# Involution with grouped products and sums on TensorE; the first attention's maxima in one even queue

## The chip, the cores and the metric

The kernel runs on one core of a Trainium2 chip. The metric is the device time of one execution in microseconds (us). Engines are named as in the profile: PE (TensorE, matrix products), PEld (its weight loads), DVE (VectorE), ACT (ScalarE), POOL (GpSimd), SP (SyncE, which issues the DMAs). SBUF is the working memory, PSUM the banks that TensorE writes to, here of 128 partitions by 512 floats.

## What is computed

A tower over two images of 64x64 pixels with 64 channels: an involution, a softmax attention with a periodic bias, a mixture of experts, then a second layer (linear attention, grouped-query attention, a second mixture). The change touches the first two.

```
# involution: 9 weights per pixel from a 64 -> 16 -> 9 bottleneck, shared by all channels
y    = relu(batchnorm(conv1_w @ x + conv1_b))            # 16 values per pixel
wdyn = conv2_w @ y + conv2_b                             # 9 taps per pixel
out[c, h, w] = sum_k x[c, h + i_k - 1, w + j_k - 1] * wdyn[k, h, w]

# first attention, 4096 tokens of 64 channels per image, one head
attn   = (Q @ K.T) / 8 + beta_0 cos(2 pi |s-t| / 24) + beta_1 cos(2 pi |s-t| / 720)
out    = softmax(attn) @ V                               # added to H, the residual
```

## The kernel before

The program is a row of stages with a barrier between them: `involution_stage`, a norm, `attention0_stage`, a norm, the first mixture, and so on. Within a stage each engine's instructions are written out in the order in which it executes them, and semaphores (`wait_ge`, `then_inc`) tie the engines together. An engine that waits holds everything queued behind the waiting instruction.

**Involution.** One partition holds one image row h of one half of the channels (2 x 64 partitions); a chunk q is eight channel planes of 512 elements in all, eight chunks. First the tap weights are made. TensorE multiplies 128 input rows (2 images x 64 channels) by `w1` for 512 pixels at a time (L122, eight products). ScalarE applies batch norm and relu into `y`, written twice side by side (L171). TensorE then takes each of 64 image columns of `y` as weights and multiplies by `w2` (L135, 64 products of 18 columns), which puts the image rows on the partitions, and ScalarE copies the taps for eight columns at a time to SBUF (L178). A row of ones, set by two memsets, carries the bias. Two further products (L143) shift the upper and lower taps by one row, since the sums are later shifted as a whole. Only when both are done does VectorE begin.

Then the chunks. VectorE makes the upper and the lower row of taps (three products each), POOL the middle one. Before, VectorE adds two of the upper products itself and hands the third to TensorE, and adds all three lower ones (L231 to L252, nine operations a chunk). TensorE accumulates five tiles a chunk through shift matrices (L152 to L160), ScalarE copies the sum to H (L181).

**First attention.** The queries of an image are worked in eight blocks of 512, so 16 blocks g. The scores are made twice. A cheap pass in bf16 parts (a step `max`: six matmuls at L536, L538 and L540 into the single bank pair `max_ps`, which VectorE reads with the bias added and reduces at L709) gives each query's maximum over 4096 keys; 16 such steps belong to a block. The exact pass (`exp`: matmuls at L566 and L569, 16 units of 256 keys, exponent on ScalarE at L623, row sums on POOL at L658 and L662) subtracts that maximum by three extra rows of the product. `pv` multiplies the exponents with V (L579). While block g's units run, block g+1's maxima are found. `close` (L717, L722, L726 on VectorE) reduces the 16 maxima, negates them and splits them into three bf16 parts; `turn` transposes these on TensorE (L551) and copies them to the rows of the operand `QB_rows` (L735); `out` and `fin` (L591, L592, L740 to L745) finish the block before.

The order of all steps comes from `attention0_steps`, and each engine walks through that list. A pair p of units is the step group `max, exp, exp, max, (max,) pv, pv`; a block has eight. The pairs 1 and 3 have three `max` steps, the pairs 0, 2, 4, 5 and 6 two, and pair 7 none; `close` stands at the end of pair 6, `turn` at the end of pair 7:

```
for i in itertools.islice(ahead, 2 if p in (1, 3) else 1):
    steps.append(("max", g + 1, i))
```

TensorE must not write `max_ps` before VectorE has read the step before (`max_read`); the first unit of a block waits for the copies of the turn (`nm_rows`).

Of the kernel before, what the change touches and what calls it, by code (L numbers as in the profile page):

```python
# [30 lines left out]
TAPS = 9  # L31
NE = 8
# [25 lines left out]
def involution_stage(nc, t, H):  # L58
# [3 lines left out]
    CONV = B * N // B // QB  # L62
    COLS = QB // S
    PAIR = 2 * COLS
    WIDE = B * 3
    with ExitStack() as ctx:
# [6 lines left out]
        w1, w2 = sb("conv1", [B * C, B * CR]), sb("conv2", [B * CR + 1, 3 * WIDE])  # L73
        shifts = sb("shifts", [P, 3, P])
        bn = sb("bn", [B * CR, 8])
        y = sb("bottleneck", [B * CR + 1, S, 2, S])
        taps = sb("taps", [P, 3 * WIDE, S])
        v_sum, v_last, v_all = sb("v_sum", [P, 2, QB]), sb("v_last", [P, 2, QB]), sb("v_all", [P, 2, QB])
# [3 lines left out]
        tap_ps, acc_ps = [ps(f"tap_ps{i}") for i in range(2)], [ps(f"acc_ps{i}") for i in range(2)]  # L82

        bn_in, w1_in, w2_in, shifts_in = sem("bn_in"), sem("w1_in"), sem("w2_in"), sem("shifts_in")
        chan_in, rows_in = [sem(f"chan_in{i}") for i in range(CONV // 2)], [sem(f"rows_in{i}") for i in range(CH)]
        ones_ready, bn_ready = sem("ones_ready"), sem("bn_ready")
        y_mm, y_ready, wt_mm, taps_ready, taps_shifted = (
            sem("y_mm"), sem("y_ready"), sem("wt_mm"), sem("taps_ready"), sem("taps_shifted"))
        v_step, g_step = sem("v_step"), sem("g_step")
        v_sum_ready, v_last_ready, v_all_ready = sem("v_sum_ready"), sem("v_last_ready"), sem("v_all_ready")  # L90
        g_sum_ready, g_last_ready = sem("g_sum_ready"), sem("g_last_ready")
        v_sum_mm, v_last_mm, v_all_mm, g_sum_mm, g_last_mm = (
            sem("v_sum_mm"), sem("v_last_mm"), sem("v_all_mm"), sem("g_sum_mm"), sem("g_last_mm"))
# [5 lines left out]
        with nc.Block() as block:  # L99
            @block.sync  # L100
            def _(sp):
                sp.dma_start(w1[:, :], t["conv1T"]).then_inc(w1_in, 16)
                for i in range(CONV // 2):
                    sp.dma_start(xc[:, i * PAIR:(i + 1) * PAIR, :],
                                 t["x_chan"][:, i * PAIR:(i + 1) * PAIR, :]).then_inc(chan_in[i], 16)
                    if i == 0:
                        sp.dma_start(bn[:, 0:5], t["bn"]).then_inc(bn_in, 16)
                        sp.dma_start(w2[:, :], t["conv2T"]).then_inc(w2_in, 16)
                sp.dma_start(shifts[:, :, :], t["shifts"]).then_inc(shifts_in, 16)
                for q in range(CH):  # L110
                    sp.dma_start(x[:, q, :, :], t["x_rows"][:, q, :, :]).then_inc(rows_in[q], 16)

            @block.tensor
            def _(pe):
                pe.wait_ge(w1_in, 16)
                for n in range(CONV + 1):
                    if n < CONV:
                        if n % 2 == 0:
                            pe.wait_ge(chan_in[n // 2], 16)
                        if n >= 2:  # L120
                            pe.wait_ge(y_ready, n - 1)
                        pe.matmul(y_ps[n % 2][0:B * CR, :], w1[:, :],  # L122
                                  xc[:, n * COLS:(n + 1) * COLS, :].rearrange("c w h -> c (w h)"),
                                  start=True, stop=True).then_inc(y_mm, 1)
                    if n:
                        m = n - 1
                        if m == 0:
                            pe.wait_ge(w2_in, 16)
                            pe.wait_ge(ones_ready, 2)
                        pe.wait_ge(y_ready, m + 1)  # L130
                        if m % 2 == 0 and m >= 4:
                            pe.wait_ge(taps_ready, m // 2 - 1)
# [5 lines left out]
                        if m % 2 == 1:  # L138
                            mm.then_inc(wt_mm, 1)
                pe.wait_ge(shifts_in, 16)  # L140
                pe.wait_ge(taps_ready, CONV // 2)
                for a in range(2):
                    pe.matmul(tap_ps[a][:, 0:WIDE * S], shifts[:, 2 - 2 * a, :],  # L143
                              taps[:, 2 * a * WIDE:(2 * a + 1) * WIDE, :].rearrange("p k w -> p (k w)"),
                              start=True, stop=True).then_inc(taps_shifted, 1)
                for q in range(CH):
# [4 lines left out]
                    pe.wait_ge(v_sum_ready, q + 1)  # L151
                    pe.matmul(acc, shifts[:, 0, :], v_sum[:, k, :], start=True, stop=False).then_inc(v_sum_mm, 1)  # L152
                    pe.wait_ge(v_last_ready, q + 1)
                    pe.matmul(acc, shifts[:, 0, :], v_last[:, k, :], start=False, stop=False).then_inc(v_last_mm, 1)
                    pe.wait_ge(g_sum_ready, q + 1)
                    pe.matmul(acc, shifts[:, 1, :], g_sum[:, k, :], start=False, stop=False).then_inc(g_sum_mm, 1)
                    pe.wait_ge(g_last_ready, q + 1)
                    pe.matmul(acc, shifts[:, 1, :], g_last[:, k, :], start=False, stop=False).then_inc(g_last_mm, 1)
                    pe.wait_ge(v_all_ready, q + 1)
                    pe.matmul(acc, shifts[:, 2, :], v_all[:, k, :], start=False, stop=True).then_inc(v_all_mm, 1)  # L160

            @block.scalar
            def _(act):
# [3 lines left out]
                for n in range(CONV + 2):  # L167
                    if n < CONV:
                        act.wait_ge(y_mm, n + 1)
                        src = y_ps[n % 2][0:B * CR, :].rearrange("c (w h) -> c w h", h=S).unsqueeze(2)  # L170
                        act.activation(y[0:B * CR, n * COLS:(n + 1) * COLS, :, :],  # L171
                                       src.broadcast_to([B * CR, COLS, 2, S]), ACT.Relu, bias=bn[:, 7:8],
                                       scale=bn[:, 6:7]).then_inc(y_ready, 1)
                    if n >= 2 and n % 2 == 1:
                        m = n // 2 - 1
                        act.wait_ge(wt_mm, m + 1)
                        src = wt_ps[m % 2][:, 0:PAIR * 3 * WIDE].rearrange("p (w k) -> p k w", k=3 * WIDE)
                        act.activation(taps[:, :, m * PAIR:(m + 1) * PAIR], src, ACT.Copy).then_inc(taps_ready, 1)  # L178
                for q in range(CH):
                    act.wait_ge(v_all_mm, q + 1)  # L180
# [27 lines left out]
            def _(dve):  # L208
                dve.memset(y[B * CR:B * CR + 1, 0:S // 2, :, :], 1.0).then_inc(ones_ready, 1)
# [10 lines left out]
                dve.wait_ge(taps_shifted, 2)  # L220
                n = 0
                part = [wt_ps[0][:, :], wt_ps[1][:, :]]
                for q in range(CH):
                    k = q % 2
                    src = lambda j: x[:, q, :, j:j + S]
                    tap = lambda a, j: tap_ps[a][:, (3 * image(q) + j) * S:(3 * image(q) + j + 1) * S]\
                        .unsqueeze(1).broadcast_to([P, ROWS, S])
                    dve.wait_ge(rows_in[q], 16)
                    if q:
# [1931 lines left out]
```

## Time and profile before

| | |
|---|---|
| median of three runs | 2810.45 us (2808.51 to 2817.42) |
| the profiled execution | 2807.28 us, its span 2805.5 us |
| busy: PE, DVE, ACT, POOL | 90%, 64%, 45%, 33% |
| involution | 0 to 101 us, granted clock 0.78 |
| norm and the attention's setup | 101 to 197 us |
| attention 0, 16 blocks | 197 to 995 us, granted clock 0.99 |
| all later stages | 995 to 2805 us |

The profile is one execution. Its busy times are sums over the span; where a stage is bound is read from the timeline, in which each row gives start, duration, engine, line, operation, the tiles written and read, their shapes and how many instructions the row merges. In brackets stands the idle time of the engine before the row and what ended it. A float32 product shows as two passes. The granted clock is TensorE's, as a share of 2.4 GHz.

### The profile page before, as it was taken

How to read it: one execution, taken by the hardware profiler on the slowest of the kernel's cores; microseconds unless marked ns; L12 is line 12 of the kernel's file. 1: busy time of each engine (PE TensorE's matmuls, PEld its weight loads, DVE VectorE, ACT ScalarE, POOL GpSimd, SP SyncE). 2: the span in 40 equal slices, each digit the busy share in tenths (PEclk: the TensorE clock that was granted, in tenths of full speed). 3: DMA queues.
4: the chain of work that ended last, by engine and by line, in shares of the span. 5: the costliest groups of instructions: out<-in, count | busy, mean ns of one | idle time of the engine just before them, and what ended most of it. 6: DMA issues, size and time to landing. Idle time of an engine off the chain costs nothing. (4 is left out here: it accounts for less than half of the span.)

```text
span 2805.5 us, 36818 instructions
## 1 busy us (share of the span) xinstructions
PE 2515.8 (90%) x14266; PEld 996.5 (36%) x14266; DVE 1789.3 (64%) x3052; ACT 1275.1 (45%) x1476; POOL 914.4 (33%) x746
## 2 busy tenths in 40 slices
PE   8569999999999959999686899999999998779998
PEld 4223333333333333333364443333333332233332
DVE  3765545555555356665665678998888883058887
ACT  1133333333333435555233576666666666633332
POOL 3337777777777810000046860000000000110000
PEclk6779999999999969999795999999999999969999
DMA  1000000000000010000000000000000000010000
GB/s 65 12 7 1 1 1 1 1 1 1 1 1 1 1 30 1 1 1 1 11 1 10 1 1 1 1 1 1 1 1 1 2 1 1 1 32 8 5 8 12
DMA packets 11807, 15.96 MB, mean 6 GB/s; under 512 B 5204, under 2 KB 9176, under 8 KB 11327
## 3 DMA queue, kind: packets, MB, share of 16 engines
q1 hardware_dynamic: 11634, 13.62, 1.8%
q8 instruction: 113, 1.85, 0.3%
q14 instruction: 60, 0.49, 0.1%
HBM read 11.20 MB, written 2.20 MB: 5 GB/s over the span
## 5 line engine op out<-in xcount | busy, mean ns | idle before, releaser
L1211 DVE TENSOR_REDUCE at_mx<-at_max_ps 128x1 f32<-128x512 f32 (+3 forms) x1152 | 669.9, 640 | 142.2 <-PE at_max_ps L1063 89.3
L1140 ACT ACTIVATE at_probs<-at_exp_ps 128x1024 f32<-128x1024 f32 (+3 forms) x576 | 524.2, 952 | 263.8 <-PE at_exp_ps L1085 203.7
L662 POOL TENSOR_TENSOR at_total<-at_total,at_probs 128x1024 f32<-128x1024 f32 x224 | 528.7, 2360 | 183.1 <-ACT at_probs L623 163.6
L709 DVE CUSTOM_DVE_ANT_0 at_with_bias<-at_max_ps,at_spread 128x1024 bf16<-128x1024 f32 x256 | 313.4, 1224 | 310.3 <-PE at_max_ps L540 309.9
L623 ACT ACTIVATE at_probs<-at_exp_ps 128x1024 f32<-128x1024 f32 x256 | 262.5, 1026 | 512.2 <-PE at_exp_ps L569 505.4
L1063 PE MATMUL at_max_ps<-at_KT,at_QT 96*128 96x512 bf16 (+3 forms) x1152 | 370.3, 371 | 4.2 <-DVE at_mx L1211 3.5
L1085 PE MATMUL at_exp_ps<-at_QT,at_KT 99*128 99x512 bf16 (+3 forms) x1152 | 331.1, 365 | 7.1 <-ACT at_probs L1140 5.0
L1475 PE MATMUL moe_up<-XT,moe_w 64*128 64x512 f32 x1280 | 332.0, 633 | 2.8 <-DVE moe_hidden L1611 2.4
L1618 DVE TENSOR_TENSOR moe_hidden<-moe_hidden,moe_gate_ps 128x1024 f32<-128x1024 f32 (+1 forms) x152 | 253.3, 1666 | 112.0 <-ACT moe_hidden L1556 101.5
L1100 PE MATMUL at_o_ps<-at_probs,at_V 128*32 128x512 f32 (+3 forms) x2304 | 288.0, 572 | 12.2 <-ACT at_probs L1140 12.0
L1183 POOL TENSOR_TENSOR at_heads<-at_heads,at_rec 128x1024 f32<-128x1024 f32 x16 | 30.4, 1902 | 742.3 <-DVE at_rec L1229 742.1
L566 PE MATMUL at_exp_ps<-at_QT,at_KT 64*128 64x512 f32 x1024 | 266.3, 597 | 4.0 <-DVE at_q_rows L735 4.0
L579 PE MATMUL at_o_ps<-at_probs,at_V 128*64 128x512 f32 x1024 | 247.7, 605 | 0.0
L1517 PE MATMUL moe_o_ps<-moe_hidden,moe_w 128*64 128x512 f32 x928 | 234.4, 610 | 1.0 <-DVE moe_hidden L1618 1.0
L1556 ACT ACTIVATE moe_hidden<-moe_up,moe_b 128x1024 f32<-128x1024 f32 x144 | 153.8, 1112 | 132.9 <-PE moe_up L1475 132.9
L1063 PEld LDWEIGHTS at_max_ps<-at_KT,at_QT 96*128 96x128 bf16 x1152 | 109.3, 98 | 267.5 <-DVE at_mx L1211 183.9
L1475 PEld LDWEIGHTS moe_up<-XT,moe_w 64*128 64x128 f32 x1280 | 111.5, 190 | 190.7 <-issue 121.1
L1562 ACT ACTIVATE moe_act_out<-moe_up 128x1024 f32<-128x1024 f32 x88 | 90.2, 1025 | 182.6 <-PE moe_up L1475 182.6
L1085 PEld LDWEIGHTS at_exp_ps<-at_QT,at_KT 99*128 99x128 bf16 x1152 | 100.9, 98 | 185.1 <-ACT at_probs L1140 97.0
L536 PE MATMUL at_max_ps<-at_KH,at_QH 64*128 64x512 bf16 x512 | 99.7, 386 | 57.2 <-DVE at_mx L709 51.2
L1611 DVE TENSOR_TENSOR moe_hidden<-moe_act_out,moe_up 128x1024 f32<-128x1024 f32 x88 | 107.5, 1221 | 45.6 <-ACT moe_act_out L1562 27.6
L1825 POOL TENSOR_TENSOR lin_qd_t<-lin_q_t,lin_q_decay 128x256 f32<-128x256 f32 x16 | 11.7, 728 | 380.0 <-ACT lin_q_t L1787 380.0
(291 smaller groups left out, 2792.2 us busy)
## 6 DMA issues: line engine op xcount, KB each, us to landing
inv_rows<-x_rows_dram SPq DMA_DIRECT2D x8, 264.0 KB, 8.3
inv_chan<-x_chan_dram SPq DMA_DIRECT2D x4, 512.0 KB, 6.7
out_dram<-U SPq DMA_DIRECT2D x16, 128.0 KB, 1.8
moe_w<-moe_w_dram SPq DMA_DIRECT2D x3, 576.0 KB
moe_w<-moe_w_dram SPq DMA_DIRECT2D x2, 704.0 KB
at_QT<-at_nm_turned SPq DMA_DIRECT2D x48, 4.0 KB, 1.7
at_k_exp_rows<-at_k_exp_rows_dram SPq DMA_DIRECT2D x1, 396.0 KB
at_q_rows<-at_bias_part SPq DMA_DIRECT2D x12, 32.0 KB
```

The source lines that it names most:

```text
L566: pe.matmul(exp_ps[n_exp % 2][:, a, :], KT[half(a), im, ks], QT[half(a), im, qs], start=True, stop=False)
L579: mm = pe.matmul(o_ps[half(a), :], V[:, g // NQ, u // SUB * 2 * SUB + a * SUB + u % SUB, :], probs[:, n_pv % PROBS, a, :], start=(u == 0), ...
L623: act.activation(probs[:, n % PROBS, :, :], exp_ps[n % 2][:, :, :], ACT.Exp).then_inc(exp_done, 1)
L662: pool.tensor_tensor(block_sum, block_sum, probs[:, n % PROBS, :, :], ALU.add).then_inc(total_step, 1)
L709: dve.tensor_tensor_reduce(with_bias[:, :], max_ps[:, :, :].rearrange("p a q -> p (a q)"), spread[:, start:start + 1024], 1.0, LOWEST, ALU ...
L1063: mm = pe.matmul(bank[:, 0:keys], QT[0:ROWS, im, q, h, s * P:(s + 1) * P], KT[0:ROWS, im, h // 2, c * QB:c * QB + keys], start=True, stop= ...
L1085: mm = pe.matmul(bank[:, c0:QB], KT[0:ROWS + M_PARTS, im, g, k * P:(k + 1) * P], QT[0:ROWS + M_PARTS, im, q, 2 * g + a, c0:QB], start=True ...
L1100: mm = pe.matmul(o_ps[32 * h:32 * h + 32, c0:QB], V[:, im, i, h // 2, :], probs[:, unit % PROBS, h % 2, c0:QB], start=(i == 0), stop=(i == ...
L1140: act.activation(probs[:, units % PROBS, :, c0:QB], exp_ps[slot % 2][:, :, c0:QB], ACT.Exp, scale=HD ** -0.5).then_inc(slot_done, 1)
L1211: dve.tensor_reduce(mx[:, n % 2, h * SUB + s, c:c + 1], max_ps[maxes % MAX_BUFS][:, 0:keys], AX.X, ALU.max).then_inc(max_read, 1)
L1475: mm = pe.matmul(up[i][:, a, :], w1[half(a), k, i, :], XT[half(a), cols], start=True, stop=True)
L1618: dve.tensor_tensor(tile, tile, gate_ps[:, :, :].unsqueeze(1).broadcast_to([P, TPU, B, QB]), ALU.mult).then_inc(weighted, 1)
```

## The change

The involution's opening: the first convolution makes 256 pixels per product, four products side by side into the four 32-partition strips of one bank, so that `y` fills 128 partitions; the relu then handles 128 x 256 elements in four operations. `w2` becomes a block matrix of 72 columns, so that one tap product serves four image columns (16 products). The bias no longer needs a row of ones in `y`: it lies in an extra row of `taps` and enters through `tap_shifts`, which now makes all three rows of taps, the middle one too, copied by ScalarE for POOL. VectorE waits for the first shift alone. In the chunks VectorE makes an operation less: two sums of two products, and the third product of each row of taps goes to TensorE by itself, which accumulates six tiles.

The first attention: the maxima form one queue over all blocks, two steps ahead of the loop, two in each pair, so that pair 7 holds the first two of the block after next. The turn's two copies go from VectorE to ScalarE. The three casts of `close` become additions of a tile of zeros.

```diff
-    CONV = B * N // B // QB
-    COLS = QB // S
+    CONV = 4
+    COLS = S // CONV // GROUPS
+    PIECE = GROUPS * COLS
...
-                        pe.matmul(y_ps[n % 2][0:B * CR, :], w1[:, :],
-                                  xc[:, n * COLS:(n + 1) * COLS, :].rearrange("c w h -> c (w h)"),
-                                  start=True, stop=True).then_inc(y_mm, 1)
+                        for g in range(GROUPS):
+                            lo = n * PIECE + g * COLS
+                            mm = pe.matmul(y_ps[n % 2][g * B * CR:(g + 1) * B * CR, 0:COLS * S], w1[:, :],
+                                           xc[:, lo:lo + COLS, :].rearrange("c w h -> c (w h)"), start=True, stop=True)
+                        mm.then_inc(y_mm, 1)
...
                         for i in range(COLS):
-                            a = (m % 2) * COLS + i
-                            mm = pe.matmul(wt_ps[m // 2 % 2][:, a * 3 * WIDE:(a + 1) * 3 * WIDE],
-                                           y[:, m * COLS + i, :, :].rearrange("c a h -> c (a h)"), w2[:, :],
-                                           start=True, stop=True)
+                            mm = pe.matmul(wt_ps[m % 2][0:S, i * GROUPS * EACH:(i + 1) * GROUPS * EACH],
+                                           y[:, m * COLS + i, :], w2[:, :], start=True, stop=True)
...
-                for a in range(2):
-                    pe.matmul(tap_ps[a][:, 0:WIDE * S], shifts[:, 2 - 2 * a, :],
-                              taps[:, 2 * a * WIDE:(2 * a + 1) * WIDE, :].rearrange("p k w -> p (k w)"),
+                for i, bank in enumerate((tap_ps[0], mid_ps, tap_ps[1])):
+                    pe.matmul(bank[:, 0:WIDE * S], tap_shifts[:, i, :],
+                              taps[:, i * WIDE:(i + 1) * WIDE, :].rearrange("p k w -> p (k w)"),
                               start=True, stop=True).then_inc(taps_shifted, 1)
...
+                act.wait_ge(taps_shifted, 2)
+                act.activation(mid_taps[:, :, :], mid_ps[:, 0:WIDE * S].rearrange("p (k w) -> p k w", w=S),
+                               ACT.Copy).then_inc(mid_ready, 1)
...
-                dve.tensor_tensor(part[0], part[1], v_tmp[:, 1, :], ALU.add).then_inc(v_step, 1)
-                dve.tensor_tensor(grid(v_tmp[:, 0, :]), src(2), tap(1, 2), ALU.mult).then_inc(v_step, 1)
-                dve.tensor_tensor(v_all[:, k, :], part[0], v_tmp[:, 0, :], ALU.add).then_inc(v_all_ready, 1)
+                    for a in range(2):
+                        if q == 0:
+                            dve.wait_ge(taps_shifted, 1 + 2 * a)
+                        dve.tensor_tensor(grid(v_last[a][:, k, :]), src(2), tap(2), ALU.mult).then_inc(v_last_ready[a], 1)
+                        dve.tensor_tensor(v_sum[a][:, k, :], part[a], v_tmp[:, a, :], ALU.add).then_inc(v_sum_ready[a], 1)
...
+    ahead = iter([("max", g, i) for g in range(1, B * NQ) for i in range(MAX_STEPS)])
+    steps += rest + [("close", 0), ("turn", 0), next(ahead), next(ahead)]
...
+            steps += itertools.islice(ahead, 1)
             steps += [("exp", g, 2 * p), ("exp", g, 2 * p + 1)]
-            for i in itertools.islice(ahead, 2 if p in (1, 3) else 1):
-                steps.append(("max", g + 1, i))
+            steps += itertools.islice(ahead, 1)
...
+                    elif step[0] == "turn":
+                        act.wait_ge(nm_turned, g + 1)
+                            act.activation(QB_rows[rows, j * QB:(j + 1) * QB], turned[rows, 0:QB], ACT.Copy).then_inc(nm_rows, 1)
...
-                            part = dve.tensor_copy(nm_p[:, :, row], nm[:, i, :].unsqueeze(2).broadcast_to([P, SUB, 2]))
+                            part = dve.tensor_tensor(nm_p[:, :, row], nm[:, i, :].unsqueeze(2).broadcast_to([P, SUB, 2]),
+                                                     zero[:, :].unsqueeze(2).broadcast_to([P, SUB, 2]), ALU.add)
```

The order of the instructions moves in three places that matter below. TensorE at the end of the involution's opening and in the first chunk, before (`inv_wt_ps` are the taps, `inv_tap_ps` the shifted ones, `inv_acc_ps` the sum):

```order
L135 MATMUL inv_wt_ps0<-inv_conv2,inv_bottleneck 128x18 x8
L122 MATMUL inv_y_ps1<-inv_chan,inv_conv1 32x512
L135 MATMUL inv_wt_ps1<-inv_conv2,inv_bottleneck 128x18 x16
L143 MATMUL inv_tap_ps0<-inv_taps,inv_shifts 128x384
L143 MATMUL inv_tap_ps1<-inv_taps,inv_shifts 128x384
L152 MATMUL inv_acc_ps0<-inv_v_sum,inv_shifts 128x512
L154 MATMUL inv_acc_ps0<-inv_v_last,inv_shifts 128x512
L156 MATMUL inv_acc_ps0<-inv_g_sum,inv_shifts 128x512
L158 MATMUL inv_acc_ps0<-inv_g_last,inv_shifts 128x512
L160 MATMUL inv_acc_ps0<-inv_v_all,inv_shifts 128x512
```

The same place after the change:

```order
L129 MATMUL inv_y_ps1<-inv_chan,inv_conv1 32x256 x4
L140 MATMUL inv_wt_ps0<-inv_conv2,inv_bottleneck 64x72 x4
L140 MATMUL inv_wt_ps1<-inv_conv2,inv_bottleneck 64x72 x4
L146 MATMUL inv_tap_ps0<-inv_taps,inv_tap_shifts 128x384
L146 MATMUL inv_y_ps0<-inv_taps,inv_tap_shifts 128x384
L146 MATMUL inv_tap_ps1<-inv_taps,inv_tap_shifts 128x384
L155 MATMUL inv_acc_ps0<-inv_v_last0,inv_shifts 128x512
L157 MATMUL inv_acc_ps0<-inv_v_sum0,inv_shifts 128x512
L159 MATMUL inv_acc_ps0<-inv_g_last,inv_shifts 128x512
L161 MATMUL inv_acc_ps0<-inv_g_sum,inv_shifts 128x512
L163 MATMUL inv_acc_ps0<-inv_v_last1,inv_shifts 128x512
L165 MATMUL inv_acc_ps0<-inv_v_sum1,inv_shifts 128x512
```

The last eight columns' 16 tap products have become eight of 72 columns for 32 image columns, there are three shifts, and a chunk is six products long, the third product of a row of taps ahead of the sum of the other two.

TensorE around pair 7 of a block, before: the last value products of pair 6, pair 7, the turn (L551), and the first steps of the next block:

```order
L579 MATMUL at0_o_ps<-at0_probs,at0_V 64x512 x4
L566 MATMUL at0_exp_ps0<-at0_QT,at0_KT 128x512 x2
L569 MATMUL at0_exp_ps0<-at0_q_rows,at0_k_exp_rows 128x512 x2
L566 MATMUL at0_exp_ps1<-at0_QT,at0_KT 128x512 x2
L569 MATMUL at0_exp_ps1<-at0_q_rows,at0_k_exp_rows 128x512 x2
L579 MATMUL at0_o_ps<-at0_probs,at0_V 64x512 x4
L551 MATMUL at0_fin_ps<-identb,at0_nm_parts 99x128 x4
L536 MATMUL at0_max_ps<-at0_KH,at0_QH 128x512 x2
L538 MATMUL at0_max_ps<-at0_KH,at0_QL 128x512 x2
L540 MATMUL at0_max_ps<-at0_KL,at0_QH 128x512 x2
L566 MATMUL at0_exp_ps0<-at0_QT,at0_KT 128x512 x2
```

After (pair 7 and the turn, now L544):

```order
L529 MATMUL at0_max_ps<-at0_KH,at0_QH 128x512 x2
L531 MATMUL at0_max_ps<-at0_KH,at0_QL 128x512 x2
L533 MATMUL at0_max_ps<-at0_KL,at0_QH 128x512 x2
L559 MATMUL at0_exp_ps0<-at0_QT,at0_KT 128x512 x2
L562 MATMUL at0_exp_ps0<-at0_q_rows,at0_k_exp_rows 128x512 x2
L559 MATMUL at0_exp_ps1<-at0_QT,at0_KT 128x512 x2
L562 MATMUL at0_exp_ps1<-at0_q_rows,at0_k_exp_rows 128x512 x2
L529 MATMUL at0_max_ps<-at0_KH,at0_QH 128x512 x2
L531 MATMUL at0_max_ps<-at0_KH,at0_QL 128x512 x2
L533 MATMUL at0_max_ps<-at0_KL,at0_QH 128x512 x2
L572 MATMUL at0_o_ps<-at0_probs,at0_V 64x512 x4
L544 MATMUL at0_fin_ps<-identb,at0_nm_parts 99x128 x4
```

Pair 7 has gained two maxima, one ahead of the exponents and one between them and the value products.

VectorE at the same place, before: the last maximum of pair 6, the chain of `close`, the copies of the turn, the next block's first maximum (L709 is the reading of a maximum, in two rows):

```order
L709 ISA at0_mx 128x1
L717 TENSOR_REDUCE at0_nm<-at0_mx 128x4
L722 CAST at0_nm_parts<-at0_nm 128x4x2
L726 TENSOR_TENSOR at0_nm<-at0_nm,at0_nm_parts 128x4
L722 CAST at0_nm_parts<-at0_nm 128x4x2
L726 TENSOR_TENSOR at0_nm<-at0_nm,at0_nm_parts 128x4
L722 CAST at0_nm_parts<-at0_nm 128x4x2
L735 COPY at0_q_rows<-at0_fin_ps 3x512 x2
L709 ISA at0_with_bias,at0_mx<-at0_max_ps,at0_spread 128x1024
```

After:

```order
L711 ISA at0_mx 128x1
L719 TENSOR_REDUCE at0_nm<-at0_mx 128x4
L724 TENSOR_TENSOR at0_nm_parts<-at0_nm,at0_zero 128x4x2
L729 TENSOR_TENSOR at0_nm<-at0_nm,at0_nm_parts 128x4
L724 TENSOR_TENSOR at0_nm_parts<-at0_nm,at0_zero 128x4x2
L729 TENSOR_TENSOR at0_nm<-at0_nm,at0_nm_parts 128x4
L724 TENSOR_TENSOR at0_nm_parts<-at0_nm,at0_zero 128x4x2
L711 ISA at0_with_bias,at0_mx<-at0_max_ps,at0_spread 128x1024
```

The maximum behind the chain is now one of pair 7, and the copies of the turn have left this queue.

## Rows read from the trace of the kernel before

**Rows 1.** Busy time by stretch: us, PE, PEld, DVE, ACT, POOL, PEclk, DMA share, GB/s

```profile
8.00:13.00 5.00, 4.29 (x9) 1.31 (x9) 1.29 (x6) 2.06 (x3) 0.00 (x0) 1.00 0.92 291
...
60.00:70.00 10.00, 10.00 (x24) 4.25 (x23) 9.65 (x16) 1.20 (x2) 9.82 (x9) 0.97 0.00 0
```

**Rows 2.** Timeline of the involution's opening: start, us, engine, line, operation, [idle before]

```profile
8.71 3.59 PE L122 MATMUL inv_y_ps<-inv_chan,inv_conv 128*32 128x512 f32 x4 [8.71 <-DMA inv_chan<-x_chan_dram]
...
19.97 3.60 PE L135 MATMUL inv_wt_ps<-inv_conv,inv_bottleneck 33*128 33x18 f32 x16
...
21.18 0.39 ACT L178 ACTIVATE inv_taps<-inv_wt_ps 128x288 f32<-128x288 f32 x1
...
52.00 0.70 DVE L231 TENSOR_TENSOR inv_wt_ps<-inv_rows,inv_tap_ps 128x512 f32<-128x512 f32 x1 [42.19 <-PE inv_tap_ps L143]
```

**Rows 3.** Timeline of the involution's chunks

```profile
49.00 1.19 POOL L196 TENSOR_TENSOR inv_g_sum<-inv_rows,inv_taps 128x512 f32<-128x512 f32 x1 [41.30 <-ACT inv_taps L178]
...
54.54 2.08 PE L152 MATMUL inv_acc_ps<-inv_v_sum,inv_shifts 128*128 128x512 f32 x2 [2.58 <-DVE inv_v_sum L240]
...
57.83 0.70 DVE L231 TENSOR_TENSOR inv_wt_ps<-inv_rows,inv_tap_ps 128x512 f32<-128x512 f32 x1
...
61.95 1.02 PE L152 MATMUL inv_acc_ps<-inv_v_sum,inv_shifts 128*128 128x512 f32 x2
...
62.81 1.02 PE L154 MATMUL inv_acc_ps<-inv_v_last,inv_shifts 128*128 128x512 f32 x2
...
100.00 0.60 ACT L181 ACTIVATE H<-inv_acc_ps 128x512 f32<-128x512 f32 x1 [5.23 <-PE inv_acc_ps L160]
```

**Rows 4.** Timeline of the attention's setup: four 64x64 products at a time

```profile
140.14 3.69 PE L507 MATMUL at_exp_ps<-XT,at_wqkv 64*64 64x512 f32 x16
```

**Rows 5.** Timeline of TensorE in block 6 of attention 0

```profile
516.99 0.39 PE L536 MATMUL at_max_ps<-at_KH,at_QH 64*128 64x512 bf16 x2
...
521.94 0.39 PE L536 MATMUL at_max_ps<-at_KH,at_QH 64*128 64x512 bf16 x2 [1.33 <-DVE at_mx L709]
...
524.56 0.39 PE L536 MATMUL at_max_ps<-at_KH,at_QH 64*128 64x512 bf16 x2
...
527.38 0.38 PE L536 MATMUL at_max_ps<-at_KH,at_QH 64*128 64x512 bf16 x2
...
529.99 0.39 PE L536 MATMUL at_max_ps<-at_KH,at_QH 64*128 64x512 bf16 x2
...
540.84 1.13 PE L566 MATMUL at_exp_ps<-at_QT,at_KT 64*128 64x512 f32 x4
...
545.92 0.43 PE L551 MATMUL at_fin_ps<-identb,at_nm_parts 128*99 128x128 bf16 x4 [0.80 <-DVE at_nm_parts L722]
...
547.32 1.13 PE L566 MATMUL at_exp_ps<-at_QT,at_KT 64*128 64x512 f32 x4 [0.21 <-DVE at_q_rows L735]
```

**Rows 6.** Timeline of VectorE at the same place

```profile
540.42 0.17 DVE L717 TENSOR_REDUCE at_nm<-at_mx 128x4 f32<-128x16 f32 x1
...
541.10 2.27 DVE L722 CAST at_nm_parts<-at_nm 128x8 bf16<-128x8 f32 x1
...
543.60 2.27 DVE L722 CAST at_nm_parts<-at_nm 128x8 bf16<-128x8 f32 x1
```

**Rows 7.** Timeline of POOL and of ScalarE at the same place

```profile
538.46 9.87 POOL L662 TENSOR_TENSOR at_total<-at_total,at_probs 128x1024 f32<-128x1024 f32 x4 [0.56 <-ACT at_probs L623]
...
542.22 2.10 ACT L623 ACTIVATE at_probs<-at_exp_ps 128x1024 f32<-128x1024 f32 x2 [2.77 <-PE at_exp_ps L569]
```

**Rows 8.** Line L726 as a whole (ns min/median/max), and its long operation with POOL's

```profile
L726 DVE TENSOR_TENSOR at_nm<-at_nm,at_nm_parts x32: 165/166/2325, 196.7 to 944.2; 128x4 f32<-128x4 f32 x32
...
391.92 2.33 DVE L726 TENSOR_TENSOR at_nm<-at_nm,at_nm_parts 128x4 f32<-128x4 f32 x1
...
391.87 4.86 POOL L662 TENSOR_TENSOR at_total<-at_total,at_probs 128x1024 f32<-128x1024 f32 x2 [0.45 <-POOL at_total L662]
```

**Rows 9.** The transposes of all 16 turns, four each (first and last start)

```profile
L551 PE MATMUL at_fin_ps<-identb,at_nm_parts x64: 219/219/345, 197.5 to 946.9; 128*99 128x128 bf16 x64
```

More of the change, by code:

```diff
@@ L31 @@
 TAPS = 9
+GROUPS = 4
 NE = 8
@@ L190, in _ @@
                     k = q % 2
-                    tap = lambda j: taps[:, WIDE + 3 * image(q) + j:WIDE + 3 * image(q) + j + 1, :].broadcast_to([P, ROWS, S])
+                    tap = lambda j: mid_taps[:, 3 * image(q) + j:3 * image(q) + j + 1, :].broadcast_to([P, ROWS, S])
                     src = lambda j: x[:, q, :, j:j + S]
@@ L630, in _ @@
                         act.activation(sums[:, :], o_ps[:, :], ACT.Copy).then_inc(o_copied, 1)
+                    elif step[0] == "turn":
+                        g = step[1]
+                        j = g % NQ
+                        act.wait_ge(nm_turned, g + 1)
+                        act.wait_ge(q_rows_in, 16 * 2 * len(QUERY_PARTS))
+                        for a in range(2):
+                            rows = slice(a * C + MAX_ROW, a * C + MAX_ROW + 3)
+                            act.activation(QB_rows[rows, j * QB:(j + 1) * QB], turned[rows, 0:QB], ACT.Copy).then_inc(nm_rows, 1)
                     if step[0] in "kqv":
@@ L728, in _ @@
                         part.then_inc(nm_ready, 1)
-                    elif step[0] == "turn":
-                        g = step[1]
-                        j = g % NQ
-                        dve.wait_ge(nm_turned, g + 1)
-                        for a in range(2):
-                            rows = slice(a * C + MAX_ROW, a * C + MAX_ROW + 3)
-                            dve.tensor_copy(QB_rows[rows, j * QB:(j + 1) * QB], turned[rows, 0:QB]).then_inc(nm_rows, 1)
                     elif step[0] == "fin":
@@ L1987, in image_blocks, with tap_rows, tap_bias_row @@
     return out.reshape(B * C, B * CR)
[L1990 to L1996 removed]
+def tap_rows(w):
+    out = np.zeros((GROUPS, B, CR, GROUPS, 3, B, 3), np.float32)
+    for g in range(GROUPS):
+        for im in range(B):
+            out[g, im, :, g, :, im, :] = w.T.reshape(CR, 3, 3)
+    return out.reshape(P, -1)
+def tap_bias_row(b):
+    out = np.zeros((3, B, 3, S), np.float32)
+    out[:, :, :, :] = b.reshape(3, 1, 3, 1)
+    return out.reshape(1, -1, S)
 def row_shifts():
@@ L2005, in row_shifts, with tap_shifts @@
             if 0 <= k < P and k // S == p // S:
+                out[k, i, p] = 1.0
+    return out
+def tap_shifts():
+    out = np.zeros((S + 1, 3, P), np.float32)
+    out[S] = 1.0
+    for i in range(3):
+        for p in range(P):
+            k = p % S - i + 1
+            if 0 <= k < S:
                 out[k, i, p] = 1.0
```

155 lines of the change are left out of this document (68 added, 87 removed).

## The prediction

> **What bounds the kernel now.** I read the busy table and the 40 slices of the page first: PE is busy 90% of the span, so gaps of PE are what can be won, and PE's slices are full except at the start and at a few stage borders. Then the timeline of the two stages that the diff touches; the others are not edited, and I let them shift as they are.
>
> The involution opens with a stretch in which PE runs small products and everybody waits: VectorE's first multiplication starts at 52.00 [rows 2]. From there VectorE sets the pace: its nine operations a chunk bring the next chunk's first at 57.83, so 5.83 us a chunk, eight chunks, and the last copy ends at 100.60 [rows 3]. TensorE's clock is at 1.2 GHz for most of it: a pass of 512 columns takes 0.86 us (four in 3.59), and the second product of the accumulation starts at 62.81, 0.86 after the first, which is two passes at 2.4 GHz [rows 2, 3]. The granted clock is 0.97 over 60 to 70 us [rows 1], and TensorE's dense products began at 54.54 [rows 3]: until about 60 they ran at the low level.
>
> In attention 0 a block of 512 queries takes (946.9 - 197.5) / 15 = 49.96 us from turn to turn [rows 9]. I call a block's eight pairs of units p0 to p7. A pair with two maxima takes 5.43 us (524.56 to 529.99), one with three 7.57 (516.99 to 524.56): TensorE stands before the third until VectorE has read the single bank of the second (the row at 521.94) [rows 5]. So a third maximum costs 2.14, of which 0.66 is its own matmuls (below) and 1.5 waiting. p7 has no maximum; there VectorE makes the negated maximum in three parts. That chain starts at 540.42 and its last cast ends at 545.87: two casts of 8 columns take 2.27 us each, and both stand until an addition on POOL is over (four additions from 538.46, 2.47 apart) [rows 6, 7]. TensorE turns the parts at 545.92 and begins the next block's exponents at 547.32, 6.48 after p7's start [rows 5].
>
> **Involution, the opening: -28.4.** The image pieces of 512 KB come at 291 GB/s [rows 1], 1.8 us each: 8.7, 10.5, 12.3, 14.1. The 16 first-convolution products (256 columns) go four at a time to four 32-wide column strips. One after another at the low clock that is 4 x 2 x 0.43 = 3.4 us a piece; side by side 0.86. The nearest row has 16 passes of 512 columns in 3.69 us on four 64x64 quarters at granted clock 0.5, where 0.86 each would be 13.8 [rows 4]: they run side by side, so I take 1.1 with weight loads. The tap products go from 64 to 16; a pass of them took 3.60 / 16 = 0.225 us and was about as long as its weight load, so I price 72 columns the same: 8 x 0.225 = 1.8 us a piece (0.9 at 2.4 GHz) [rows 2]. PE's queue is then: convolution 8.7 to 9.8 and 10.5 to 11.6, taps to 13.4, convolution to 14.5, taps to 16.3, convolution to 17.4, taps to 19.2 and 21.0. ScalarE's work (0.39 for a 128x288 copy [rows 2], 0.2 to hear of it) is beside it but for the last, to 21.6. The first tap shift, 384 of 512 columns in two passes, is 1.3; the middle shift and its new copy are POOL's wait alone, 1.8 later. VectorE starts at about 23.6 instead of 52.0. The second shift is no longer awaited, the two memsets go, and the DMAs for the new matrices (some 140 KB) lie ahead of the rows but half a microsecond long.
>
> **Involution, the chunks: -1.7.** VectorE has eight operations of 0.6 instead of nine with two stalls: 4.8. POOL's four of 1.19 stay [rows 3]. TensorE gets six products instead of five: 6 x 0.86 = 5.16 at 2.4 GHz, which becomes the pace. It starts at 25.6. I give it the same 6 us at the low level as before, which do 3.5 products; the other 44.5 take 38.3, so 69.9, and 0.8 for the last copy: 70.7 against 100.6. The whole stage: -30. Bounds: a clock at 2.4 GHz throughout, -38; strips one after another (+8), or the low level lasting through two more chunks (+5.2 each), -12.
>
> **Attention 0.** Two three-maximum pairs a block become two-maximum pairs: -2 x 2.14 = -4.28. p7 receives two maxima, and the question is what VectorE is doing then. Its queue after p6 is the closing chain, and p7's first maximum stands behind it, p7's second behind that on TensorE, and behind this the value products and the turn.
>
> The chain's three casts become additions of a zero tile, which have two SBUF inputs. The trace has such an operation in the same chain, L726: 165 / 166 / 2325 ns [rows 8]. The short ones begin in the pause between two POOL additions. The long one began at 391.92, 0.05 us after POOL's addition at 391.87, and took 2.33, POOL's whole operation [rows 8]. So I charge the addition the same wait as the cast. That does not double here: with a maximum ahead of them p7's exponents come 0.66 later, ScalarE's first ends at 542.22 + 0.66 + 1.03 = 543.9 instead of 543.25 [rows 7], and POOL's third addition cannot start before. The second part still waits to 543.37; the third is free, and the chain ends at 543.8.
>
> The Trainium skill (SBUF — State Buffer, "Who interferes with whom") says that a VectorE instruction with two SBUF inputs contends with a GpSimd instruction that reads SBUF, as copies in a two-port mode do. This speaks against the exchange of the casts, and the long row agrees; were only the casts held, the second rival would be the forecast.
>
> Now TensorE in p7, on the clock of [rows 5 to 7]: maximum and exponents 540.84 + 2.82 = 543.66 (524.56 to 527.38 in rows 5); its second maximum waits until VectorE has read the first, 543.8 + 1.3 = 545.1; that maximum and the value products take 5.43 - 2.82 = 2.61, to 547.7. The turn follows without waiting. Its two copies go to ScalarE, idle there; nearest is its 128x512 copy, 0.60 [rows 3], so with overlap 1.15 against about 0.9 on VectorE: exponents 1.40 + 0.3 after the turn, 549.4, so 8.6 instead of 6.48: +2.1. Bounds for the two copies: no change and +0.6.
>
> Per block: -4.28 + 2.1 = -2.2. That holds for blocks 1 to 13: -28.4. Block 14 has no maxima in p7: -4.0. In block 0 two maxima stand ahead of the loop with nothing between them: 2.14 each at 2.4 GHz, 2.8 at 1.2, and the late clock adds about 1.5; so +7 + 2.1 - 4.3 = +4.8. The last turn +0.3. One block before was 0.9 shorter than the rest and may not be again. Sum: -26.4. The five matmul kinds of a pair stay as they are, and POOL's 4.9 us a pair fits into 5.43.
>
> **Sum.** The profiled execution took 2807.3 (span 2805.5 and 1.8 around it): 2807.3 - 30 - 26.4 = 2750.9. The median of the runs shown is 3.2 above the profiled one; I say 2752.
>
> **Rivals.** Second: the zero additions do not wait. Then the chain is over by 541.7, p7 costs 5.43, and a block 46.3: 13 x -3.75, block 14 -4.6, block 0 +3, the rest +1.2, together -49; 2728 with the involution. For it: the median of L726's 32 operations is short. Against: where those stood. Chance 0.2.
>
> Third: the third part waits too, because POOL is ahead of what I reckon. Chain to 545.9, and the gain of a block is eaten: attention +2, time 2780. For it: this is the chain of today. Against: the exponents' 0.66; only 0.3 us of slack. Chance 0.1.
>
> Fourth, slower: every one of the five additions in the chain waits out its own POOL operation. The chain then lasts until POOL has nothing left, about 550; TensorE waits 7.8 us before p7's second maximum, a block costs +4.1, block 0 +11 and attention +65, time 2844. It decides from a chain that ends after 548.4 on, the fourth wait. Against: an operation that follows a wait at once finds the pause, which is why L726's median is 166 [rows 8]. Chance 0.03. That the edit does nothing is not open: the order shows both moves.
>
> **How the numbers follow.** Forecast 0.64, second 0.2, third 0.1, slower 0.03, the rest an involution that gains 12. The range 2722 to 2778 takes in the second with an opening some 6 us faster and the first with a stage that gains 12 only, and leaves out the third and fourth. Runs of this kernel can't tell less than about 0.3%, 8 us, from no change. Slower is the fourth case, 0.03; within 0.3% would be the third together with the slowest opening and more, 0.03; faster the others, 0.94.
>
> **What would show it.** The involution's last copy at about 71 us, VectorE's first multiplication at 22 to 25, TensorE without gaps from chunk 1 on with 5.16 a chunk. In attention 0, no wait before a maximum in p1 and p3; one of about 1.5 us before p7's second maximum; one long addition of a zero per block and not two; turns 47.8 apart. If turns lie 46.3 or 50 apart, my step on the wait was wrong; if VectorE starts after 30, the strips or the clock.

## The result and the profile after

The changed kernel takes 2746.85 us (median of four runs, 2745.41 to 2754.88), the kernel before 2811.79 beside it: ratio 0.9779, 95% interval 0.9765 to 0.9793. The forecast was 2752. The profiled execution is the longest of the four (2754.88, span 2753.2); what sets it apart is told below.

By stages the profile loses and gains against before as follows. The involution's last copy ends at 65.48 instead of 100.60 (-35.1; forecast -30). Norm and setup keep their length: the first turn is at 162.9 instead of 197.5. Attention 0 takes 768.6 us from its first turn to its last product instead of 797.5 (-28.9; forecast -26.4).

The involution's opening and first chunks, a timeline as in [rows 2, 3]:

```profile
8.69 1.08 PE L129 MATMUL inv_y_ps<-inv_chan,inv_conv 128*32 128x256 f32 x8 [8.69 <-DMA inv_chan<-x_chan_dram]
...
12.26 1.08 PE L129 MATMUL inv_y_ps<-inv_chan,inv_conv 128*32 128x256 f32 x8 [2.49 <-DMA inv_chan<-x_chan_dram]
13.27 1.22 PE L140 MATMUL inv_wt_ps<-inv_conv,inv_bottleneck 128*64 128x72 f32 x8
...
16.46 0.64 PE L129 MATMUL inv_y_ps<-inv_chan,inv_conv 128*32 128x256 f32 x8
...
20.08 0.69 DVE L239 TENSOR_TENSOR inv_wt_ps<-inv_rows,inv_tap_ps 128x512 f32<-128x512 f32 x1 [10.22 <-PE inv_tap_ps L146]
...
22.01 1.12 PE L155 MATMUL inv_acc_ps<-inv_v_last,inv_shifts 128*128 128x512 f32 x2 [0.76 <-DVE inv_v_last L244]
...
24.72 1.13 PE L159 MATMUL inv_acc_ps<-inv_g_last,inv_shifts 128*128 128x512 f32 x2 [0.72 <-POOL inv_g_last L209]
```

VectorE starts at 20.08 instead of 52.00. The same eight convolution passes take 1.08 us at 12.26 and 0.64 at 16.46: between them TensorE has gone from 1.2 to 2.4 GHz, and it stays there (two passes of 512 columns then take 1.02). TensorE's last waits in the chunks are those of chunk 0, on VectorE and on POOL; from then on a chunk is 5.15 us (the last copies):

```profile
59.73 0.60 ACT L189 ACTIVATE H<-inv_acc_ps 128x512 f32<-128x512 f32 x1 [4.55 <-PE inv_acc_ps L165]
64.88 0.60 ACT L189 ACTIVATE H<-inv_acc_ps 128x512 f32<-128x512 f32 x1 [4.55 <-PE inv_acc_ps L165]
```

TensorE in p7 of a block of attention 0, to be laid beside [rows 5]:

```profile
495.65 0.39 PE L529 MATMUL at_max_ps<-at_KH,at_QH 64*128 64x512 bf16 x2
...
498.24 0.38 PE L562 MATMUL at_exp_ps<-at_q_rows,at_k_exp_rows 35*128 35x512 bf16 x2
499.78 0.39 PE L529 MATMUL at_max_ps<-at_KH,at_QH 64*128 64x512 bf16 x2 [1.15 <-DVE at_mx L711]
...
502.40 0.43 PE L544 MATMUL at_fin_ps<-identb,at_nm_parts 128*99 128x128 bf16 x4
...
504.12 1.13 PE L559 MATMUL at_exp_ps<-at_QT,at_KT 64*128 64x512 f32 x4 [0.54 <-ACT at_q_rows L631]
```

VectorE, POOL and ScalarE there, to be laid beside [rows 6, 7]:

```profile
495.23 0.17 DVE L719 TENSOR_REDUCE at_nm<-at_mx 128x4 f32<-128x16 f32 x1
495.43 0.25 DVE L724 TENSOR_TENSOR at_nm_parts<-at_nm,at_zero 128x8 bf16<-128x8 f32 x1
495.72 0.17 DVE L729 TENSOR_TENSOR at_nm<-at_nm,at_nm_parts 128x4 f32<-128x4 f32 x1
495.78 2.35 POOL L664 TENSOR_TENSOR at_total<-at_total,at_probs 128x1024 f32<-128x1024 f32 x1
495.92 2.26 DVE L724 TENSOR_TENSOR at_nm_parts<-at_nm,at_zero 128x8 bf16<-128x8 f32 x1
...
498.41 0.19 DVE L724 TENSOR_TENSOR at_nm_parts<-at_nm,at_zero 128x8 bf16<-128x8 f32 x1
498.50 1.22 DVE L711 CUSTOM_DVE_ANT_0 at_with_bias<-at_max_ps,at_spread 128x1024 bf16<-128x1024 f32 x1
498.69 4.85 POOL L664 TENSOR_TENSOR at_total<-at_total,at_probs 128x1024 f32<-128x1024 f32 x2 [0.56 <-ACT at_probs L616]
...
502.86 1.20 ACT L631 ACTIVATE at_q_rows<-at_fin_ps 3x512 bf16<-3x512 bf16 x2 [3.17 <-PE at_fin_ps L544]
```

The second part starts 0.14 after a POOL addition and lasts until that is over; the third finds POOL idle. In blocks 2 and 3 the long operation is a subtraction (2.19 and 2.31 us) and no part. The last chain, in block 14, whose p7 holds no maximum, is the control: there POOL's four additions follow each other without the pause, and two parts wait, as in [rows 6]:

```profile
875.44 9.86 POOL L664 TENSOR_TENSOR at_total<-at_total,at_probs 128x1024 f32<-128x1024 f32 x4 [0.56 <-ACT at_probs L616]
...
878.09 2.27 DVE L724 TENSOR_TENSOR at_nm_parts<-at_nm,at_zero 128x8 bf16<-128x8 f32 x1
...
880.59 2.27 DVE L724 TENSOR_TENSOR at_nm_parts<-at_nm,at_zero 128x8 bf16<-128x8 f32 x1
```

In a steady block TensorE waits for the maximum behind the chain (1.15), and once more for the copies of the turn (0.54): these are the only two gaps of such a block. The transposes of all 16 turns, to be laid beside [rows 9]:

```profile
L544 PE MATMUL at_fin_ps<-identb,at_nm_parts x64: 219/219/346, 162.9 to 883.1; 128*99 128x128 bf16 x64
```

The turns lie 52.5 apart in block 0, 47.77 in most, 46.12 in block 14. Before, they lay 50.09 apart in most blocks and 48.7 and 49.23 in two.

Where the profiled run lost 8 us again: the first mixture begins 63.2 us earlier than before (961.7 against 1024.9), the stage behind it only 55.7 earlier; the last mixture adds 3. Its first 25 us, after (first row) and before (second), with the granted clock behind the five busy times:

```profile
962.00:987.00 25.00, 25.00 (x160) 18.25 (x158) 11.44 (x36) 10.27 (x14) 3.73 (x2) 0.53 0.01 1
```

```profile
1025.00:1050.00 25.00, 24.64 (x184) 14.25 (x184) 13.27 (x37) 15.02 (x18) 3.89 (x2) 0.76 0.01 3
```

That stage ran longer at 1.2 GHz in this execution (granted 0.53 against 0.76 over these 25 us). The other three executions took 2745.4 to 2747.3, which agrees with that being this one's alone, but they have no trace, so it is not shown.

### The profile page after: what moved, and what is told of

Its sections match the earlier page's. It is cut to its first block and busy times, and to the rows that moved or that the text cites. A ratio compares the mean times of both kernels' runs of the same rounds, so it can differ in the third digit from the quotient of the medians.

```text
span 2753.2 us, 36691 instructions
## 1 busy us (share of the span) xinstructions
PE 2494.4 (91%) x14204; PEld 985.1 (36%) x14204; DVE 1735.8 (63%) x3011; ACT 1286.6 (47%) x1505; POOL 911.1 (33%) x746
## 5 line engine op out<-in xcount | busy, mean ns | idle before, releaser
L1821 POOL TENSOR_TENSOR lin_qd_t<-lin_q_t,lin_q_decay 128x256 f32<-128x256 f32 x16 | 11.7, 729 | 388.0 <-ACT lin_q_t L1783 388.0
```

## The experiments

Ratios are to the kernel before; the whole change has 0.9779.

**The parts alone.** One kernel has the new involution with the old attention, one the reverse.

> The involution's part of the change alone; the attention as before. In the profile of the whole change the last copy of the involution ended at 65.5 us instead of 100.6. Theory (the two parts are independent and add up): last copy at 65 to 66 us, turns of attention 0 50.0 us apart as before, time 2812 - 35 = 2777 (2772 to 2782). Rival (part of the 35 us comes back in the stages behind, by another phase of TensorE's clock): last copy at 65 to 66 us but time over 2785.

> The attention's part alone; the involution as before. In the profile of the whole change the attention from its first turn to its last product took 768.6 us instead of 797.5. Theory: the same 29 us here, turns 47.8 us apart, block 0 about 52.5, time 2812 - 29 = 2783 (2778 to 2788). With the involution's part alone the two gains then make up 64 us, the difference of the medians. Rival (the attention owes some of its gain to the earlier end of the involution, by the clock at its start): less than 20 us, over 2792.

Measured: 2773.25 (0.9867, 0.9844 to 0.9891) and 2778.87 (0.9883, 0.9857 to 0.9909). The last copy ends at 65.3 in the first, with turns 50.10 apart; in the second turns are 47.77 apart, block 0 takes 52.89. Both theories hold: the attention's turns are the same with either involution. The gains, 38 and 33 us, add up to 71 against 65, which their intervals allow.

**Casts or additions of zeros.**

```diff
-  part = dve.tensor_tensor(nm_p[:, :, row], nm[...], zero[...], ALU.add)
+  part = dve.tensor_copy(nm_p[:, :, row], nm[...])
```

> The whole change, but the three parts of the maximum are made by casts again, not by additions of zeros. Theory (cast and addition wait for the same POOL operation; which of the three parts waits is set by where POOL stands, and p7's first maximum has moved that): one long cast per block, turns 47.8 us apart, time 2747 (2743 to 2751). Rival 1 (casts wait twice, as before): PE's wait before p7's second maximum goes from 1.15 to about 3.3 us, turns 49.9 apart, 2775. Rival 2 (the addition waits because of its second SBUF input, and the cast would not): turns 46.6 apart, 2731.

2746.67 (0.9768, 0.9738 to 0.9797), turns 47.76. The cast stands where the addition stood, just as long:

```profile
450.78 2.26 DVE L724 CAST at_nm_parts<-at_nm 128x8 bf16<-128x8 f32 x1
...
453.27 0.19 DVE L724 CAST at_nm_parts<-at_nm 128x8 bf16<-128x8 f32 x1
```

So that edit of the change gained nothing that these runs can tell; the third part's wait went because of where POOL stands, as the last chain of the changed kernel shows.

**Rest values in PSUM.** What waits is tested by taking away an SBUF operand, once with the additions and once with casts (the edit of the run before). The parts themselves are still written to SBUF.

```diff
-  nm, zero = sb("nm", [P, 3, SUB]), sb("zero", [P, SUB])
+  zero = sb("zero", [P, SUB])
+  nm = fin_ps[:, QB - 3 * SUB:QB].rearrange("p (i s) -> p i s", s=SUB)
```

> The whole change, and the three rest values of the negated maximum (tile nm, 128x12) lie in unused columns of a PSUM bank, so that no addition or subtraction of the closing chain reads two operands from SBUF. Theory (the second part waits for POOL because it reads SBUF beside it; with one operand from PSUM it does not): no part over 0.3 us, the chain ends some 2 us earlier, TensorE's 1.15 us before p7's second maximum goes, turns 46.6 us apart, 13 blocks: 2747 - 15 = 2732 (2728 to 2736). Rival (what waits is the write of the parts or something else in that pause, not the number of SBUF inputs): one part of 2.3 us per block as before, turns 47.8, 2747.

> The kernel of the run before with the rest values in PSUM, but the parts made by casts instead of additions of zeros. Theory (a cast that reads PSUM has no SBUF input and is not held): turns 46.6 us apart, 2732. Rival (casts are held whatever they read): one cast of 2.3 us per block, turns 47.8, 2747.

2727.92 (0.9695, 0.9671 to 0.9719) and 2726.49 (0.9689, 0.9668 to 0.9709), both a little under the 2732 expected; turns 46.45 apart in both, and TensorE's wait before p7's second maximum is gone. The parts of all blocks, with additions (behind the bar busy us and mean ns of one) and with casts:

```profile
L725 DVE TENSOR_TENSOR at_nm_parts<-at_fin_ps,at_zero 128x8 bf16<-128x8 f32 x48 | 9.3, 193 | 1.6
```

```profile
L725 DVE CAST at_nm_parts<-at_fin_ps 128x8 bf16<-128x8 f32 x48 | 9.3, 193 | 1.6
```

No part waits, and not because POOL is elsewhere. The second part of a chain with additions:

```profile
485.39 4.86 POOL L665 TENSOR_TENSOR at_total<-at_total,at_probs 128x1024 f32<-128x1024 f32 x2 [0.57 <-ACT at_probs L617]
488.00 0.19 DVE L725 TENSOR_TENSOR at_nm_parts<-at_fin_ps,at_zero 128x8 bf16<-128x8 f32 x1
```

POOL's second addition of this row begins at 487.90, so the part starts 0.10 behind it, much as in the changed kernel (0.14), and takes 0.19 instead of 2.26. For the parts only the source has moved, so that they are held by what they read from SBUF is shown, for both kinds; for the subtractions, whose result moved to PSUM too, source and target are not told apart. The Trainium skill (SBUF — State Buffer, "Who interferes with whom") says that a VectorE instruction with at most one SBUF input and outside the two-port modes does not contend with GpSimd; these rows agree. The cast from SBUF has one SBUF input as well and waited 2.26; by that sentence it must run in a two-port mode, and no row here shows the mode.

**The turn.** Its copies on VectorE again; or its transposes ahead of p7's value products (this edit, without the lines taken out at the old place):

```diff
             steps += itertools.islice(ahead, 1)
+            if g + 1 < B * NQ and p == PAIRS - 1:
+                steps.append(("turn", g + 1))
             if g or p:
```

> The whole change, but the turn's two copies are on VectorE again. In the profile of the change ScalarE's two take 1.20 us together (502.86 to 504.06) and TensorE waits 0.54 us for them in each block. Theory: two on VectorE take about 0.8 to 0.9 (as before), the exponents start 0.3 to 0.4 earlier, turns 47.4 apart, 15 blocks, 5 us: 2742 (2738 to 2746). Rival (VectorE's copies begin only when POOL's last addition of the block is over, 0.7 us after the transposes): turns 48.0 apart, 2750.

> The whole change, but the turn's transposes stand ahead of the value products of p7 on TensorE and not behind them (its copies stay on ScalarE). Theory (the copies, 1.2 us, then lie beside the value products, 1.9 us): TensorE does not wait for the copies any more (0.54 us in 15 blocks), turns 47.2 us apart, 2747 - 8 = 2739 (2735 to 2743). Rival (TensorE waits at the earlier transposes for the closing chain or for ScalarE behind the exponents instead): no gain, 2747 or above.

2742.69 (0.9758, 0.9735 to 0.9782), turns 47.45: as expected, VectorE's two copies take 0.88 against 1.20, so the move to ScalarE costs 0.32 a block. The early turn: 2737.02 (0.9736, 0.9715 to 0.9757), turns 46.97, and TensorE's wait for the copies is gone. Block 14, with two waiting parts, is longer than in the change (47.15 against 46.12): the earlier transposes wait 2.65 for its chain. Two more blocks are longer, 49.66 and 48.41. In the longer of these two parts wait as well, here the first and the third, which costs the block nearly all of its gain, as in the prediction's third rival; in the other a subtraction waits (2.30):

```profile
301.93 2.40 DVE L724 TENSOR_TENSOR at_nm_parts<-at_nm,at_zero 128x8 bf16<-128x8 f32 x1
...
304.83 4.84 POOL L664 TENSOR_TENSOR at_total<-at_total,at_probs 128x1024 f32<-128x1024 f32 x2 [0.56 <-ACT at_probs L616]
304.99 2.24 DVE L724 TENSOR_TENSOR at_nm_parts<-at_nm,at_zero 128x8 bf16<-128x8 f32 x1
```

The chain's reduction stands 0.20 us ahead of a POOL addition there (301.72 and 301.92); in the steady blocks it is 0.55, as in the changed kernel's rows (495.23 and 495.78). A wait that hangs on where another engine stands can come back.

**Both together**, casts from PSUM and the early turn:

> Both edits of the attention that gained by themselves, together: rest values in PSUM with casts, and the turn ahead of p7's value products. Theory (they remove two different waits of TensorE, 1.15 and 0.54 us a block, and an earlier turn gave 0.8 by itself): turns 46.45 - 0.8 = 45.6 us apart, 15 blocks: 2727 - 12 = 2715 (2710 to 2720). Rival (with the chain out of the way another wait takes the second one's place, VectorE behind the maxima or ScalarE behind the exponents): turns 46.4 apart, 2727.

2711.64 (0.9631, 0.9615 to 0.9647), turns 45.64 apart, as expected; by the medians 35 us faster than the change. TensorE has no gap left in a steady block.

**Five products a chunk.** VectorE adds the third lower product itself:

```diff
-  pe.matmul(acc, shifts[:, 2, :], v_last[1][:, k, :], ...)
+  dve.tensor_tensor(part[0], part[1], v_tmp[:, 1, :], ALU.add)
+  ...
+  dve.tensor_tensor(v_sum[1][:, k, :], part[0], v_tmp[:, 0, :], ALU.add)
```

> The whole change, but in the involution's chunks VectorE adds the third product of the lower row of taps itself, as before the change: nine operations a chunk, five products on TensorE. Theory (VectorE then sets the pace with 5.83 us a chunk as before, against TensorE's 5.15 now): last copy at 65.5 + 8 x 0.68 = 71 us, time 2747 + 5.4 = 2752 (2748 to 2756); so the opening alone is worth about 30 us of the 35. Rival (the stalls in VectorE's chain of nine came from the low clock of TensorE and are gone): 5.4 us a chunk or less, last copy at 67.5 or earlier, 2749.

2749.49 (0.9775, 0.9758 to 0.9793): by the time alone this can't be told from the change. The rows can. A chunk takes 5.83 us, as before the change, at 2.4 GHz too (two passes of 512 columns in 1.02):

```profile
27.36 0.70 DVE L237 TENSOR_TENSOR inv_wt_ps<-inv_rows,inv_tap_ps 128x512 f32<-128x512 f32 x1
...
33.19 0.70 DVE L237 TENSOR_TENSOR inv_wt_ps<-inv_rows,inv_tap_ps 128x512 f32<-128x512 f32 x1
```

The theory on the pace holds, my 5.4 us does not: from VectorE's first operation to the last copy it is 48.3 us against 45.4, so 2.9. Of the 2.5 between, 1.5 is the changed kernel's chunk 0, in which TensorE waits for POOL (22.01 to 28.63, 6.6 instead of 5.15); the other 1.0 is that TensorE's chunks start 1.9 behind VectorE's first operation.

**Tap products of 18 columns again**, four for each one of 72:

```diff
+  for g in range(GROUPS):
+      at = i * GROUPS * EACH + g * EACH
+      mm = pe.matmul(wt_ps[m % 2][0:S, at:at + EACH], y[:, m * COLS + i, :], w2[:, g * EACH:(g + 1) * EACH], ...)
```

> The whole change, but a tap product takes 18 columns of the weights again, so that four of them serve what one of 72 columns does: 64 products, as many as before the change; nothing else differs. Theory (the many short products are what made the opening long, and TensorE's clock falls to 1.2 GHz behind them as before the change): 0.22 us each, VectorE's first multiplication at 28 us or later, the first chunks at the low level, last copy at 74 or later, time 2756 or more. Rival (the clock stays at 2.4 GHz because the rest is shorter): 0.14 us each as in the row of before at the high level, 48 more of them: first multiplication at about 26, last copy 71.5, 2753. Second rival (the short products were not what cost; the four strips were): first multiplication before 23, 2749 or less.

2758.32 (0.9799, 0.9781 to 0.9817): the first theory, except that the clock does not fall behind these products; it has not risen before them. The intervals of the two times overlap; the rows are 11 us apart. VectorE starts at 31.11, the last copy ends at 77.3.

```profile
21.78 7.02 PE L142 MATMUL inv_wt_ps<-inv_conv,inv_bottleneck 128*64 128x18 f32 x64
29.38 1.62 PE L148 MATMUL inv_tap_ps<-inv_taps,inv_tap_shifts 65*128 65x384 f32 x2 [0.58 <-ACT inv_taps L185]
...
35.06 1.91 PE L159 MATMUL inv_acc_ps<-inv_v_sum,inv_shifts 128*128 128x512 f32 x2
36.77 1.29 PE L161 MATMUL inv_acc_ps<-inv_g_last,inv_shifts 128*128 128x512 f32 x2
37.89 1.02 PE L163 MATMUL inv_acc_ps<-inv_g_sum,inv_shifts 128*128 128x512 f32 x2
```

TensorE issues these products without a pause and stays at 1.2 GHz through them and on to 37 us; the two passes then go from 1.91 to 1.02. So 11.0 of the 31.9 us by which VectorE starts earlier come from the 72 columns: 48 products fewer, and a clock that rose at 16 us. No run takes the other 20.9 apart, but its rows and those of the kernel before the change do, from start to start: the tap products take 14.1 instead of 26.0 (as many passes, with weights half as wide), the convolution 4.1 instead of 13.7, the stretch from the last tap product to VectorE's start 2.3 instead of 3.5; against that stands a wait of 1.8 for the second image piece.

**Small loads ahead of the image.**

```diff
+  sp.dma_start(bn[:, 0:5], t["bn"]); sp.dma_start(w2[:, :], t["conv2T"])   # moved ahead of the first piece
```

> The whole change, but the DMAs of the batch norm's constants and of the tap weights (2.5 and 36 KB) are issued ahead of the first image piece and not between the first and the second. In the profile of the change the second piece came at 12.26 and not at 10.5. Theory (the pieces that are under way share the engines, so the second ends late whatever stands between): first product about 0.9 later, second piece still at 12.2 or later, no gain: VectorE's first multiplication at 20 to 21, 2747 to 2748. Rival (the two small loads held the second piece up): second piece at 10.5 to 11, VectorE's first multiplication at about 18.7, 2745.

2750.77 (0.9765, 0.9748 to 0.9782), no difference to the change that these runs can tell. My theory was wrong, the rival right in its mechanism:

```profile
10.06 1.08 PE L128 MATMUL inv_y_ps<-inv_chan,inv_conv 128*32 128x256 f32 x8 [10.06 <-DMA inv_chan<-x_chan_dram]
11.30 1.08 PE L128 MATMUL inv_y_ps<-inv_chan,inv_conv 128*32 128x256 f32 x8 [0.15 <-DMA inv_chan<-x_chan_dram]
```

The second piece no longer trails the first by 3.6 us but by 1.2; what lay between was the small loads. The first comes 1.4 later for it, and VectorE starts at 19.25, 0.83 earlier. That is no gain shown: in the other eight traces with the opening of the change the second piece trails by 3.0 to 4.6, and VectorE starts anywhere from 19.4 to 21.9. The 1.2 lies outside that, the 19.25 only just. The 11.0 of the 18-column kernel would be 9.3 to 11.7 against these traces.

## Why the prediction was right

**Opening: the mechanism right, -31.9 instead of -28.4.** Three terms of the sum were off. The second piece was to land at 10.5 and came at 12.26: I had the pieces follow each other without the small loads between (+1.8). A tap pass was priced at 0.225 from the row of before and took 1.22 / 8 = 0.15. The row of before loads weights 128 columns wide, the new one 64 (the row on 18 columns: 7.02 / 64 = 0.11 a pass, half of before's at the same clock): I carried a price to another weight. The Trainium skill (TensorE: Matmul & The Clock Gate, "LDWEIGHTS (loading the stationary operand)") has a weight load's time go by its columns, not its rows; these two passes agree (33 rows and 128 columns in 0.225, 128 rows and 64 columns in 0.11). And the clock rose at 16 us. The steps of the forecast end at 22.9, and no row stands behind the 0.7 from there to its 23.6. The strips were right: 1.08 against 1.1. ScalarE's copies, right at 0.4, take sixteen image columns each, before as after, not eight as I wrote of the kernel before.

**Chunks: -3.2 instead of -1.7** (-1.5 by the forecast's own 47.1 against 48.6). The 6 us at the low level, worth 3.0, did not come; the chunks ran at 2.4 GHz throughout. Against it stands chunk 0, 6.6 us long instead of 5.15, since TensorE waits for POOL's 1.2 us operations; that I had not priced. The pace, forecast at 5.16 a chunk by TensorE, is 5.15.

**Attention 0: right step by step.** On p7's own clock the second part ends at +2.53 (forecast 2.53), the third POOL addition starts at +3.04 (3.06), the chain ends at +2.95 (2.96); exponents follow the turn after 1.72 (1.70) and p7's start after 8.47 (8.6). Block 14 gains 3.97 (4.0), block 0 costs 3.8 (4.8). No wait is left before a maximum in p1 and p3. That the steady turn distance is 47.77 (47.8) is in part luck: I set out from 49.96, the mean of all blocks with the two short ones in it, where a steady block took 50.09, and it gained 2.32, not 2.2. The sum is 2.5 short: 1.0 in block 0, and 1.5 in blocks 1 to 13, which gained 29.0 where I had 27.5 with the allowance for the short block.

**Rivals.** The second, turns of 46.3, is what the PSUM kernels do (46.45): its mechanism was right, its condition is not in the change. That its 2728 is what they take is luck in part: the involution gains 5 more there than it counts with, and it takes off from 2807 (and 46.3 is 3.66 under 49.96, not its 3.75). The argument that the median of the subtractions shows where they stand held: in blocks 2 and 3 one stood beside a POOL addition and waited, with the median at 165 ns. Of the fourth, slower case nothing was seen: of the five operations of a chain at most two waited over 1 us, in every kernel.

**The time.** The stages gained 64.0 where I had 56.4, so 7.6 more: 5.1 in the involution, 2.5 in the attention. The median missed by only 5.2, and that is luck: the forecast took off from 2808.4 (a part of the 3.2 between profile and median, without a reason given), while the kernel before took 2811.79 beside the result.

## What to carry to other kernels

A small VectorE operation between long GpSimd operations can cost one of these; look at its longest duration, not the median, and at the other engine's row at the same instant, and then at where its operands lie. When a product's shape changes, price the weight load and the columns by themselves. An engine's wait for work that it has itself started just before can be covered by starting that work one step earlier, as the turn shows, if the step does not move other operations into a new wait.

## What the runs showed that I had not expected

With 18-column tap products TensorE ran on without a pause from 21.78 to 29 us and stayed at 1.2 GHz; with 72-column ones it was at 2.4 GHz from 16 us. Why is open. And at the start of these profiles the column of the granted clock reads 1.00 (0 to 16 us in the changed kernel, to 37 us with 18 columns) while the rows have the durations of 1.2 GHz; there only the rows tell. The 0.78 given for the involution before holds such a stretch too (8.7 to 12.2 us).
